# First stage of a two-layer kernel: order of low parts, projections and first decay rows changed; the scan's masks made in one operation a step

**Trace summary.** The page is one execution under the profiler, slowest core; times in us unless marked ns, Lnnn a source line. Parts: engine busy times, 40 slices in busy tenths (PEclk is TensorE's granted clock), DMA queues, the critical chain, the costliest instruction groups (busy, mean ns, idle before and its releaser), DMA issues. The chain is left out here.

```text
span 2915.3 us, 50718 instructions
## 1 busy us (share of the span) xinstructions
PE 2774.8 (95%) x16392; PEld 2219.8 (76%) x16392; DVE 1948.6 (67%) x3402; ACT 1772.4 (61%) x3144; POOL 1306.6 (45%) x1227
## 2 busy tenths in 40 slices
PE   4799999999999999999999978999999999999997
PEld 3677777777777777777777766888888788787875
DVE  6567778778677677677786755666565565555665
ACT  3687787787877877877877733444443444434433
POOL 2367577576676676675766643212120211112003
PEclk7899999999999999999999979999999999999998
DMA  3222222232221212222222111101010100101001
GB/s 123 103 80 73 76 90 73 75 102 71 73 84 61 90 67 83 86 79 74 86 71 70 59 41 44 44 21 46 15 51 15 44 27 31 36 22 44 15 15 47
DMA packets 65703, 175.12 MB, mean 60 GB/s; under 512 B 15552, under 2 KB 22080, under 8 KB 65472
## 3 DMA queue, kind: packets, MB, share of 16 engines
q1 hardware_dynamic: 65472, 172.32, 17.4%
HBM read 166.65 MB, written 5.31 MB: 59 GB/s over the span
## 5 line engine op out<-in xcount | busy, mean ns | idle before, releaser
L1594 ACT ACTIVATE probs<-a_s,nmax 128x128 f32<-128x128 f32 (+3 forms) x256 | 135.5, 529 | 462.9 <-DVE nmax L1634 456.9
L840 POOL TENSOR_TENSOR M<-srow,cf 128x512 f32<-128x512 f32 x256 | 298.2, 1186 | 88.0 <-DMA srow<-scratch_s_row 83.2
L751 DVE SCALAR_TENSOR_TENSOR hs<-pj,cw,hs 128x511 f32<-128x511 f32 (+2 forms) x384 | 286.2, 745 | 22.6 <-ACT hs L683 13.5
L832 POOL TENSOR_TENSOR yb<-hst,cf 128x512 f32<-128x512 f32 x128 | 154.9, 1210 | 269.8 <-ACT hst L716 246.1
L787 DVE TENSOR_TENSOR M<-M,cbm 128x512 f32<-128x512 f32 x256 | 257.6, 1016 | 10.0 <-issue 6.8
L73 PE MATMUL ob<-wo_h,gh 128*128 128x512 f32 x512 | 251.8, 492 | 7.3 <-DVE gl L808 4.3
L1469 POOL TENSOR_TENSOR awo_l<-araw,awo_h 128x1024 fp32r<-128x1024 f32 x16 | 39.9, 2493 | 462.0 <-ACT awo_h L1465 462.0
L73 PE MATMUL pj<-xh,whs_h 128*128 128x512 f32 x512 | 212.8, 416 | 22.6 <-POOL whs_l L825 8.5
L777 DVE TENSOR_TENSOR xdt<-tb,cf 128x512 f32<-128x512 f32 x128 | 88.4, 691 | 203.1 <-issue 144.7
L1640 DVE TENSOR_TENSOR pT_l<-a_t,pT_h 128x128 fp32r<-128x128 f32 (+3 forms) x256 | 124.4, 486 | 130.2 <-ACT pT_h L1601 130.2
L75 PE MATMUL ob<-wo_h,gl 128*128 128x512 f32 x512 | 202.9, 396 | 0.0
(11 more groups left out here) (270 smaller groups left out, 8293.5 us busy)
## 6 DMA issues: line engine op xcount, KB each, us to landing
srow<-scratch_s_row SPq DMA_DIRECT2D x128, 512.0 KB, 4.8
raw<-in_scan_pieces SPq DMA_DIRECT2D x96, 512.0 KB, 3.3
araw<-in_attention_pieces SPq DMA_DIRECT2D x64, 512.0 KB, 3.2
raw<-in_bc_pieces SPq DMA_DIRECT2D x16, 256.0 KB, 2.6
scratch_coef<-coef SPq DMA_DIRECT2D x1, 2624.0 KB, 11.1
cf<-scratch_coef SPq DMA_DIRECT2D x14, 164.0 KB, 4.3
x_raw<-in_xT SPq DMA_DIRECT2D x2, 1024.0 KB, 6.5
acc<-in_x SPq DMA_DIRECT2D x1, 2048.0 KB, 16.1
```

The costliest lines, as they stand in the source:

```text
L751: dve.scalar_tensor_tensor(out[:, shift:], bank[:, 0:SEQ - shift], w[:, 3 - shift:4 - shift], out[:, shift:], ALU.mult, ALU.add).then_inc( ...
L832: pool.tensor_tensor(yb[i % 4][:, :, :], hst[i % 2][:, :, :], coef(half, SKIP, 0), ALU.mult).then_inc(skip_ready, 1)
L840: pool.tensor_tensor(M[n % 4][:, :, :], srow[i % 2][:, 4 * a:4 * a + 4, :], cf[half][:, at:at + 4].unsqueeze(2).broadcast_to([P, 4, P]), A ...
L1594: act.activation(probs[i % NZ][:, :], sb_[i % 2][:, 0:width], ACT.Exp, bias=nmax[:, i:i + 1], accum_out=rsum[:, i:i + 1]).then_inc(s_read[ ...
```

**Timings so far.**

- median of 3 runs: 2921.1 us (2917.22 to 2921.55)
- profiled execution, its own time: 2917.0 us
- its span in the profile: 2915.3 us
- TensorE busy in the span: 2774.8 us (95%)
- VectorE, ScalarE, GpSimd busy: 1948.6, 1772.4, 1306.6 us
- mean granted TensorE clock: 0.979 of full speed
- row load of one step (512 KB), issue to landing: 4.8 us median
- store of all coefficients (2,624 KB), issue to landing: 11.1 us
- load of x for the residual (2,048 KB), issue to landing: 16.1 us

**Task.**

```python
proj = einsum('bsd,ed->bse', x, in_proj_w)            # gate | hs, B, C | dt
hBC  = silu(causal_conv4(proj[hs, B, C]) + conv_b)    # 4 taps in time
dt   = clip(softplus(proj[dt] + dt_bias), 0, 100)
A_cum = cumsum(dt * -exp(A_log))                      # in chunks of 128 tokens
L    = exp(segsum(A_dt))                              # 128 x 128 decay mask per head and chunk
Y_diag = einsum(C, B, L, hs * dt)                     # inside a chunk
Y_off  = einsum(C, states before the chunk, exp(A_cum))
y = (Y_diag + Y_off + hs * D) * silu(gate)
out = rmsnorm_by_group(y) @ out_proj_w.T
x = layernorm(x + out)                                # then three more layers, not touched
```

**Patch.** The order of the first stage changes: two of the six gate and hs low parts on GpSimd wait for the clamp; the first two early projections are read on VectorE right behind the reciprocal and two more ahead of the sums; SyncE fetches the first two rows there; and GpSimd and ScalarE make the first mask's difference, relu and exponential there. For that, M and srow are allocated ahead of the first stage, and four dt tiles share memory with x_raw. In the scan, every mask is made by one operation of 8 heads on each engine in place of two of 4.

```diff
-BEFORE_SUMS = 2
+BEFORE_DECAY, BEFORE_SUMS = 2, 4
+DECAYS = ("decay",)
+RELUS = ("relu",)
...
-    pre, mag, u, um1, is1, lnu, dt, am = (S.sb(name, [P, NT, H]) for name in ("pre", "mag", "u", "um1", "is1", "lnu", "dt", "am"))
+    pre, mag, u, um1 = (x_raw[:, k, :].rearrange("p (t h) -> p t h", h=H) for k in range(KD))
+    is1, lnu, dt, am = (S.sb(name, [P, NT, H]) for name in ("is1", "lnu", "dt", "am"))
...   # VectorE, first stage
             step(dve.reciprocal(dt[:, :, :], um1[:, :, :]))
+            for what, i in EARLY_PROJECTIONS[:BEFORE_DECAY]:
+                stages(0, what, i)
             dve.wait_ge(act_done, LN_MADE)
...
             step(dve.tensor_scalar(am[:, :, :], am[:, :, :], CLAMP, None, ALU.min), "am")
-            for what, i in EARLY_PROJECTIONS[:BEFORE_SUMS]:
+            for what, i in EARLY_PROJECTIONS[BEFORE_DECAY:BEFORE_SUMS]:
                 stages(0, what, i)
...   # SyncE
                 sp.dma_start(cf[i][:, :], coef[:, i, :]).then_inc(cf_full[i], 16)
+            sp.wait_ge(rows_stored, 16)
+            for n in range(2):
+                stages(0, "rows", n)
             sp.dma_start(D["coef"].rearrange("g p n -> p g n"), coef[:, :, :]).then_inc(coef_stored, 16)
...   # GpSimd
-            for n in range(EARLY_PIECES):
+            for n in range(4):
+                stages(0, "split", n)
+            pool.wait_ge(vstep, done_at["am"])
+            for n in range(4, EARLY_PIECES):
                 stages(0, "split", n)
...
-            pool.wait_ge(vstep, done_at["dt"])
             pool.tensor_copy(slots(DT), grouped(dt)).then_inc(coef_ready, 1)
             pool.wait_ge(act_done, SUM_COPIED)
             pool.tensor_copy(slots(SUM), grouped(Ssum)).then_inc(coef_ready, 1)
+            for what in DECAYS:
+                stages(0, what, 0)
...   # ScalarE
-            for what, i in EARLY_PROJECTIONS[BEFORE_SUMS:]:
+            stages(0, *EARLY_PROJECTIONS[BEFORE_SUMS])
+            for what in RELUS:
+                stages(0, what, 0)
+            for what in DECAYS:
+                stages(0, what, 0)
+            for what, i in EARLY_PROJECTIONS[BEFORE_SUMS + 1:]:
                 stages(0, what, i)
...   # orders of the scan
-ACT_SLOT = [("project", -2), ("split0", 0), ("split1", 0), ("turn", -1), ("gate", 0), ("hturn", 0), ("relu0", 1), ("relu1", 1),
-            ("tile", 0), ("bturn", 0), ("decay0", 1), ("bc", 0), ("square", -1), ("decay1", 1), ("silu", 0), ("bcsilu", 0)]
-DVE_SLOT = [("decay1", 0), ("split0", 0), ("hturn", 0), ("xdec", 0), ("project", -2), ("split1", 0), ("turn", -1), ("off", 0),
-            ("diag", 0), ("tile", 0), ("bc", 0), ("cb", 0), ("decay0", 1), ("state", 0)]
-POOL_SLOT = [("gate", -1), ("rms", -2), ("decay0", 1), ("decay1", 1), ("split0", 0), ("hturn", 0), ("carry", 0), ("split1", 0),
+ACT_SLOT = [("project", -2), ("split0", 0), ("split1", 0), ("turn", -1), ("gate", 0), ("hturn", 0), ("relu", 1),
+            ("tile", 0), ("bturn", 0), ("bc", 0), ("square", -1), ("decay", 1), ("silu", 0), ("bcsilu", 0)]
+DVE_SLOT = [("decay", 0), ("split0", 0), ("hturn", 0), ("xdec", 0), ("project", -2), ("split1", 0), ("turn", -1), ("off", 0),
+            ("diag", 0), ("tile", 0), ("bc", 0), ("cb", 0), ("state", 0)]
+POOL_SLOT = [("gate", -1), ("rms", -2), ("decay", 1), ("split0", 0), ("hturn", 0), ("carry", 0), ("split1", 0),
...   # TensorE, diagonal products
-                        after(pe, m_ready, g, 2 * STEPS, 2 * i + a)
+                    after(pe, m_ready, g, STEPS, i)
...   # VectorE; GpSimd and ScalarE likewise: [P, HH, P] in place of [P, 4, P]
-                    dve.tensor_tensor(M[n % 4][:, :, :], M[n % 4][:, :, :], cbm[:, b, i % NZ, :].unsqueeze(1).broadcast_to([P, 4, P]),
+                    dve.tensor_tensor(M[i % 2][:, :, :], M[i % 2][:, :, :], cbm[:, b, i % NZ, :].unsqueeze(1).broadcast_to([P, HH, P]),
                                       ALU.mult).then_inc(m_ready, 1)
...   # SyncE, scan's block
-            sp.wait_ge(rows_stored, 16)
             groups(sp, SP_ORDER, sp_work(sp))
```

More of the change, by code:

```diff
@@ L376, in scan @@
         BT, CTr = S.sb("BT", [P, NB, SEQ]), S.sb("CT", [P, NB, SEQ])
+        M = [S.sb(f"M{i}", [P, HH, P]) for i in range(2)]
+        srow = [S.sb(f"srow{i}", [P, HH, P]) for i in range(2)]
         pj = [S.ps(f"pj{i}") for i in range(2)]
@@ L394, in scan, with is_early @@
         coef_stored, rows_stored, acc_full = S.sem("coef_stored"), S.sem("rows_stored"), S.sem("acc_full")
-        def is_early(what, i):
+        def is_early(order, what, i):
+            if what in DECAYS + RELUS:
+                return order is not DVE_ORDER and i == 0
+            if what == "rows":
+                return i < 2
             if what in ("load", "split"):
@@ L406, in groups @@
                 if i >= 0:
-                    if not is_early(what, i):
+                    if not is_early(order, what, i):
                         stages(0, what, i)
@@ L549, in stages @@
                 elif what == "rows":
-                    after(sp, diff_ready, g, 2 * STEPS, 2 * (i - 2) + 1)
+                    after(sp, diff_ready, g, STEPS, i - 2)
                     first = (2 * g + half_of(i)) * HH * P
@@ L624, in stages @@
                     after(pe, xdt_ready, g, STEPS, i)
-                    for a in range(2):
-                        after(pe, m_ready, g, 2 * STEPS, 2 * i + a)
[L627 to L631, removed]
+                    after(pe, m_ready, g, STEPS, i)
+                    for h in range(HH):
+                        for rows in (slice(0, HP), slice(HP, P)):
+                            done = pe.matmul(yd[rows, h * HP:(h + 1) * HP], M[i % 2][:, h, rows], xdt[i % 2][:, h, :],
+                                             start=True, stop=True)
                     done.then_inc(yd_ready, 1)
@@ L716, in stages @@
                     act.activation(flat(hst[i % 2][:, :, :]), tb[:, :], ACT.Copy).then_inc(hst_ready, 1)
[L717 to L724, removed]
+                elif what == "relu":
+                    after(act, diff_ready, g, STEPS, i)
+                    act.activation(flat(M[i % 2][:, :, :]), flat(M[i % 2][:, :, :]), ACT.Relu).then_inc(e_relu, 1)
+                elif what == "decay":
+                    after(act, e_relu, g, STEPS, i)
+                    act.activation(flat(M[i % 2][:, :, :]), flat(M[i % 2][:, :, :]), ACT.Exp, scale=-1.0).then_inc(e_ready, 1)
                 elif what == "turn":
@@ L768, in stages @@
                     after(dve, cb_ready, g, NB, i)
-                    after(dve, m_ready, g, 2 * STEPS, 2 * (i + 3) * NZ - 1 - 2 * STEPS)
+                    after(dve, m_ready, g, STEPS, (i + 3) * NZ - 1 - STEPS)
                     dve.tensor_tensor(cbm[:, i, :, :], tb[:, :].rearrange("p (z l) -> p z l", l=P),
@@ L781, in stages @@
                     dve.tensor_tensor(xdec[:, :, :], heads(tb[:, :]), coef(half_of(i), DT_DECAY, tile_of(i)), ALU.mult).then_inc(xdec_ready, 1)
-                elif what in ("decay0", "decay1"):
-                    n = 2 * i + int(what[-1])
+                elif what == "decay":
                     b = (i // NZ) % 2
-                    after(dve, e_ready, g, 2 * STEPS, n)
+                    after(dve, e_ready, g, STEPS, i)
                     after(dve, cb_read, g, NB, b)
-                    dve.tensor_tensor(M[n % 4][:, :, :], M[n % 4][:, :, :], cbm[:, b, i % NZ, :].unsqueeze(1).broadcast_to([P, 4, P]),
+                    dve.tensor_tensor(M[i % 2][:, :, :], M[i % 2][:, :, :], cbm[:, b, i % NZ, :].unsqueeze(1).broadcast_to([P, HH, P]),
                                       ALU.mult).then_inc(m_ready, 1)
@@ L832, in stages @@
                     pool.tensor_tensor(yb[i % 4][:, :, :], hst[i % 2][:, :, :], coef(half, SKIP, 0), ALU.mult).then_inc(skip_ready, 1)
-                elif what in ("decay0", "decay1"):
-                    a = int(what[-1])
-                    n, half = 2 * i + a, half_of(i)
+                elif what == "decay":
+                    half = half_of(i)
                     after(pool, row_full[i % 2], g, STEPS // 2, i // 2, 16)
@@ L838, in stages @@
                     after(pool, yd_ready, g, STEPS, i - 2)
-                    at = (SUM * NT + tile_of(i)) * HH + 4 * a
-                    pool.tensor_tensor(M[n % 4][:, :, :], srow[i % 2][:, 4 * a:4 * a + 4, :],
-                                       cf[half][:, at:at + 4].unsqueeze(2).broadcast_to([P, 4, P]), ALU.subtract).then_inc(diff_ready, 1)
+                    at = (SUM * NT + tile_of(i)) * HH
+                    pool.tensor_tensor(M[i % 2][:, :, :], srow[i % 2][:, :, :],
+                                       cf[half][:, at:at + HH].unsqueeze(2).broadcast_to([P, HH, P]), ALU.subtract).then_inc(diff_ready, 1)
                 elif what == "carry":
@@ L883, in scan @@
         gh, gl = S.sb("gh", [P, CT, P], R), S.sb("gl", [P, CT, P], R)
-        M = [S.sb(f"M{i}", [P, 4, P]) for i in range(4)]
         prev = S.sb("prev", [P, HH, HP])
```

(1 more changed line is left out.)

**After the run.** The edit saved 1.0% of the run time.

| | before | changed kernel |
|---|---|---|
| median | 2920.27 us (4 runs) | 2890.45 us (4 runs) |
| ratio, 95% interval | | 0.9895 (0.9881 to 0.9909) |
| profiled execution, its span | 2915.3 us | 2888.4 us |
| first transpose of the scan's block | 85.79 us | 75.17 us |
| first C·B product | 93.49 us | 76.72 us |

One of the four executions of the changed kernel took 3944.77 us at a mean granted clock of 0.65; the ratio goes by the other three.

The account below looks back on a forecast made before the run. The prediction took TensorE to bound the kernel from 120 us on, with only the first stage leaving it idle. Its terms, 0.5 - 8 - 6 + 2 = -11.5 us, gave 2909.5 us, range 2900 to 2919.

Parts of the forecast that it names:

- The premise: From 120 us on TensorE bounds the kernel, busy all 100.00 us of 120 to 220 us; only the first stage idles it.
- The whole masks, put at 0: In the scan, masks of 8 heads touch 128 steps, but TensorE hides VectorE; only small issue costs go: 0 us.
- The sum of the first stage: First stage up to the scan's first masks: 0.5 - 8 - 6 + 2 = -11.5 us.
- Chain to the sums, +0.5: Ahead of TensorE's sums: moving low parts off GpSimd frees about 4.1 us, early taps cost 4.6; net +0.5 us.
- Block start, -8: Scan's block starts near 77.5 us instead of 85.75, as fewer taps follow the sums but ScalarE awaits GpSimd's difference: -8 us.
- First mask ready at the scan's start, -6: With masks ready, the first C·B product starts about 2 us into the scan's block instead of 7.7: -6 us.
- Collisions of stores and loads, +2: Allowance given back for stores and loads that collide: +2 us.
- The way to a slower kernel: In the scan, diagonal products wait 0.2 us in each of 128 steps: +26 us, so 2935 us; chance of slower 0.06.

**Why the prediction was wrong.**

The direction was right, the size and the range were not: 2909.5 us (2900 to 2919) was forecast, 2890.45 measured. The main cause of the surplus lies in the attention stage, whose code is unchanged. There ScalarE stood still each time its loop jumped back, and the shorter program of the changed kernel moved the loop to a place where it does not: 988.8 us for this stage became 972.4. Of the 26.9 us between the two profiled executions, 10.8 were gained up to the end of the scan and 16.4 in the attention stage (1.0 us was lost between the two, and 0.7 gained behind them). The other 3 us of the 30 between the medians lie in the choice of executions: the profiled one of the kernel before took 2917.0 us, its median was 2920.27.

- **The premise: from 120 us on the kernel is bound by TensorE, and only the first stage leaves it idle.** It was read from 120 to 220 us, where it holds, and carried over the other 2,700 us. In the attention stage before, TensorE waited 8.7 us and 6.7 us for results that came late behind ScalarE's gaps.
- **The whole masks, put at 0 ("only small issue costs go").** This step failed, with two effects of opposite sign. The whole masks shortened ScalarE's program, so that its attention loop of 277 instructions began at instruction 819 instead of 917. At the old place ScalarE stood still 2.1 us at each of the loop's six jumps back, and again 1.0 us one operation later, with 36 instruction packets fetched on one queue in that stage; at the new place it did not, with 7 packets, all ahead of the first jump. That the place alone does it was shown both ways: 30 idle instructions ahead of the loop of the kernel before took it from 2920.06 to 2903.08 us, and 98 ahead of the changed kernel's loop, which put it back to 917, took that from 2890.45 to 2910.17. In the scan itself the whole masks cost time: with them alone the scan ended 11.5 us later; with the new first stage alone it ended 17.1 us earlier, against 10.8 with both. So the cost in the changed kernel is 6.3 us. About 3.3 of it come at the first steps of seven groups, 0.47 us each: VectorE's waits for the high parts of the output weights rose from 12.5 to 25.2 us, and TensorE waits for what VectorE makes behind them. That ScalarE's one long exponential, which stands ahead of these high parts, makes them late is argued from the order of its work; no run put it elsewhere. Another 1.1 us is lost once at the start of the scan, and the cause of the rest stays open.
- **The sum of the first stage (+0.5 - 8 - 6 + 2 = -11.5 us).** Its direction and most of its mechanisms were right, its size too small: the first C·B product came 16.8 us earlier. The new first stage alone took the kernel from 2920.06 to 2901.08 us.
  - *Chain to the sums, +0.5.* The size was right, in part by luck. The dt operation took 1.23 us instead of 3.25, and its twin likewise, once GpSimd's low parts had moved; the taps cost 4.5 us (36.51 to 40.96), and the sums began at 48.85 us instead of 48.56. Two effects that the forecast lacked nearly cancelled: the reciprocal ahead of the taps began 0.48 us later, and the clamp took 0.69 us instead of 1.41.
  - *Block start, -8.* It was -10.6. The forecast kept TensorE's sums at their old length. Before, TensorE had idled 13.38 us ahead of the sums and began them at the lower of its two levels (1.2 and 2.4 GHz); in the changed kernel it ran projections right ahead of them and made them all at the upper one (granted clock 1.00 from 48.5 to 53.2 us, against 0.63). The first pair took 1.02 us instead of 2.08, and ScalarE copied them at 52.48 us instead of 54.00. The first difference on GpSimd then began at 65.59 us, where 67.5 was forecast. TensorE was not done at 63 to 66 us, as forecast, but at 67.4: the fourth hs projection waited 5.89 us for VectorE's taps of the third and began at 62.92. That cost nothing, as ScalarE came to the first pass over its result only at 69.57 us, behind the exponential.
  - *First mask ready at the scan's start, -6.* Right: 7.7 us from the block's start to the C·B product became 1.6.
  - *Collisions of stores and loads, +2.* Not needed: the coefficients' store took 13.3 us instead of 11.1 and the residual load 18.1 instead of 16.1, but nothing in this stage waited for either.
- **The way to a slower kernel (a whole mask at the head of each step makes each diagonal product 0.2 us late, +26 us).** It did not come as told; TensorE was busy for 100.00 us of 120 to 220 us as before. The slips that come again and again, 0.47 us each, fall once in a group, not in each step.

The Trainium skill, page "Runtime: NRT & Kernel Launch", section "Instruction fetch mechanics", says that a taken branch to code outside the resident pages forces a fetch before execution goes on. The two loop placements agree with that: packets and gap come and go together, and three packets fall into the 5 us around one jump back. The same section puts the blocks at 16 KiB; here queue 8's packets are that large (1.82 MB / 111 = 16.4 KB), but those of queue 14, whose number changed with the place of ScalarE's loop, are 8.2 KB and come singly too (one from 2040 to 2060 us before), and the measurement decides. Which places stall was tried at five only (915 and 917 stall; 819, 821 and 947 do not, by the count of instructions in the built programs); why these two do, and how many blocks stay resident, was not settled.

**What to carry to other kernels.**

A change of the instruction count of one engine moves every later loop of that engine in its code, and the place alone can decide whether the loop stalls when it jumps back: here 2.7 us for each of six jumps (132.8 us a turn against 130.1). Look for "issue" idle time ahead of the first operation of each loop body and for the number of instruction packets in that stage, and where both show, try idle instructions ahead of the loop. When a change earns more than its place in the chain allows, compare the ends of the stages first: that located the surplus before any run. Merging two operations in an in-order queue can delay unrelated work queued between or behind them, even where the engine as a whole has slack (ScalarE was busy for 60% of the span here); what the runs show is the later work, and the merging as its cause is argued.

**What the runs showed of the hardware.**

- The same loop of 277 ScalarE instructions ran seven turns with 6 or 7 packets of 8.2 KB on one instruction queue in the whole attention stage at three places (819, 821 and 947), none of them behind the first jump back, and with 36 to 38 at two others (915 and 917), five for each jump back, with a gap of about 2.2 us at the loop's first operation (12.9 us in 6 jumps in the kernel before, 13.1 with the changed kernel's loop put back).
- The places 819, 821 and 947 agree with a period of 128 instructions (819 and 947 are 128 apart); this is what the runs allow, not a proof, and nothing between these places and 915 was tried.
- 98 instructions that only wait on satisfied semaphores filled a gap of 8.8 us on ScalarE at most, 90 ns each or less (8.8 us / 98, an upper bound since a load of 5.0 us lies in the same gap).
